# Eleven gathered node blocks instead of ten, and the edge fetches of all dense blocks moved into the first stage

### Which function is being tuned?

```python
x = x + gnn(layernorm(x), edge_index)      # gnn: h = x @ W; norm = dinv[src] * dinv[dst]
                                           #      out = segment_sum(h[src] * norm, dst) + b; PReLU
x = x + ffn(layernorm(x))                  # ffn: route on the mean row, top 2 of 8 experts,
                                           #      gelu(z @ W1 + b1) @ W2 + b2, weighted, + z, layernorm
```

### What does the change do?

Blocks 4, 8, ..., 44 (eleven) are gathered in place of 5, 9, 14, ..., 45 (ten), so 38 blocks are dense in place of 39, and a gathered block is always spread over three dense windows. The raw edges of dense blocks 0 to 2 are fetched as before. Those of the other 35 are fetched by GpSimd ahead of everything else that it does for the blocks, in seven sets of five, into a staging tile with room for two sets, and stored to DRAM; SyncE loads them from there when a buffer is free. The staging tile lies where rows 4 to 8 of the ring are, so that only four rows are gathered before the ring's other five. The identity is added to the diagonal tile of the adjacency by VectorE in place of GpSimd.

```diff
-GFIRST, GCYCLE = (5, 9), 9
+GFIRST, GCYCLE = (4,), 4
+SET = 5
...
+    FIRST_RAW, EARLY_ROWS = 3, 4
+    SETS = [(lo, min(lo + SET, ND)) for lo in range(FIRST_RAW, ND, SET)]
...
+    raw_dram = nc.dram_tensor("raw_dram", (T, ROWS, P * 2), I32, kind="Internal").ap()
...
+        stage = room("stage", [ROWS, 2 * SET, P, 2], I32)
... SyncE
+            def load_edges(i):
+                j = (i - FIRST_RAW) // SET
+                sp.wait_ge(staged[j % 2], j // 2 * 16 + 16)
+                sp.wait_ge(raw_free, i + 1)
+                sp.dma_start(raw[:, i % 2, :, :].rearrange("r p s -> r (p s)"), raw_dram[i, :, :]).then_inc(raw_in[i % 2], 16)
...
+                for i in range(FIRST_RAW + 1, 7):
+                    load_edges(i)
...
+                    if d in DENSE[:ND - 5]:
+                        load_edges(DENSE.index(d) + 5)
... GpSimd
+                def fetch_set(j):
+                    lo, hi = SETS[j]
+                    if j > 1:
+                        pool.wait_ge(staged[j % 2], j // 2 * 16)
+                    for i in range(lo, hi):
+                        fetch_edges(i, stage[:, j % 2 * SET + i - lo, :, :]).then_inc(stage_in[j % 2], 16)
+
+                def store_set(j):
+                    lo, hi = SETS[j]
+                    pool.wait_ge(stage_in[j % 2], 16 * sum(SETS[m][1] - SETS[m][0] for m in range(j % 2, j + 1, 2)))
+                    g.dma_start(raw_dram[lo:hi, :, :].rearrange("b r x -> r b x"),
+                                stage[:, j % 2 * SET:j % 2 * SET + hi - lo, :, :].rearrange("r b p s -> r b (p s)")).then_inc(staged[j % 2], 16)
...
-                    if i + 1 < ND:
-                        add_loop(i + 1)
-                    if i + 4 < ND:
-                        load_edges(i + 4)
...
                     if i == FROM - 2:
-                        for n in range(RING):
+                        for n in range(EARLY_ROWS, RING):
                             gather(n)
...
-                load_edges(3)
-                add_loop(0)
+                for j in range(len(SETS)):
+                    fetch_set(j)
+                    if j:
+                        store_set(j - 1)
+                store_set(len(SETS) - 1)
+                for n in range(EARLY_ROWS):
+                    gather(n)
+                for h in range(2):
+                    pool.wait_ge(staged[h], (len(SETS) + 1 - h) // 2 * 16)
... VectorE
+                def add_loop(i):
+                    dve.wait_ge(bank_kept, i * (STEPS * SG) + (STEPS * SG + SG))
+                    own = adj[i % 2][:, DENSE[i] * P:(DENSE[i] + 1) * P]
+                    v.tensor_tensor(own, own.bitcast(F32), ident[:, :], ALU.add).then_inc(loop_added, 1)
...
                     hot_step(b, k, 2)
+                    add_loop(b - 1)
...
                 x1_stats(T - 2, (T - 2) % 2, 0)
+                add_loop(ND - 1)
```

More of the change, by code:

```diff
@@ L107, in gnn_ffn_kernel @@
     LAST = (ND - 1) % 2
-    assert DENSE[ND - 3:] == [T - 3, T - 2, T - 1] and BY_SP % 2 == 0 and DENSE[FROM + 2] + 1 >= BY_SP <= GATHERED[0] and NGATH % 2 == 0
+    assert DENSE[ND - 3:] == [T - 3, T - 2, T - 1] and BY_SP % 2 == 0 and DENSE[FROM + 2] + 1 >= BY_SP <= GATHERED[0] and NGATH % len(GFIRST) == 0
     def items(i, s):
@@ L245, in gnn_ffn_kernel @@
         lists = room("lists", [P, 2, GCH, 2], I32)
-        room = tenants(RING_AT, TAB_AT)
+        room = tenants(RING_AT, RING_AT + EARLY_ROWS * 2 * D * WORD)
         W = room("W", [P, KD, D + 1])
@@ L254, in gnn_ffn_kernel @@
         pick = room("pick", [ROWS, 2, T])
+        room = tenants(RING_AT + EARLY_ROWS * 2 * D * WORD, RING_AT + RING * 2 * D * WORD)
+        stage = room("stage", [ROWS, 2 * SET, P, 2], I32)
+        room = tenants(RING_AT + RING * 2 * D * WORD, RING_AT + RING * (2 * D + P) * WORD)
         turned_x = room("turned_x", [P, 2, D])
@@ L392, in gnn_ffn_kernel @@
         x1_by_sp = [sem(f"x1_by_sp{k}") for k in range(2)]
+        raw_first = [sem(f"raw_first{i}") for i in range(FIRST_RAW)]
+        stage_in = [sem(f"stage_in{h}") for h in range(2)]
+        staged = [sem(f"staged{h}") for h in range(2)]
         raw_in = [sem(f"raw_in{k}") for k in range(2)]
@@ L558, in load_list @@
                 sp.dma_start(lists[:, m % 2, :, :], pairs.rearrange("e s -> (e s)")[ds(at, 2 * P * GCH)].rearrange("(p c s) -> p c s", c=GCH, s=2)).then_inc(list_in[m % 2], 16)
+            def load_edges(i):
[3 more added lines that the diff above has]
+                sp.dma_start(raw[:, i % 2, :, :].rearrange("r p s -> r (p s)"), raw_dram[i, :, :]).then_inc(raw_in[i % 2], 16)
             with sp.If(is_dense(sp)):
-                for lo, hi in TABLE_PARTS:
+                for part, (lo, hi) in enumerate(TABLE_PARTS):
+                    if part == 4:
+                        load_edges(FIRST_RAW)
                     if lo < HELD:
@@ L685, in _, with fetch_edges, load_edges @@
                 last_row, last_edge = pool.to_reg(T * P - 1), pool.to_reg(2 * EDGES)
[L687 to L692, removed]
+                def fetch_edges(i, to):
+                    return g.indirect_dma_start(
+                        out=to.rearrange("r p s -> r (p s)"), out_offset=None,
                         in_=pairs[0:EDGES + P, :].rearrange("(r p) s -> r (p s)", p=P),
                         in_offset=bass.IndirectOffsetOnAxis(ap=starts[:, DENSE[i]:DENSE[i] + 1], axis=1),
[L695 to L701, removed]
+                        bounds_check=last_edge)
+                def load_edges(i):
+                    pool.wait_ge(raw_free, i + 1)
+                    fetch_edges(i, raw[:, i % 2, :, :]).then_inc(raw_first[i], 16)
+                def fetch_set(j):
[9 more added lines that the diff above has]
+                                stage[:, j % 2 * SET:j % 2 * SET + hi - lo, :, :].rearrange("r b p s -> r b (p s)")).then_inc(staged[j % 2], 16)
                 def gather(n):
@@ L739, in _ @@
                 pool.wait_ge(starts_ready, 1)
-                for i in range(3):
+                for i in range(FIRST_RAW):
                     load_edges(i)
@@ L969, in _ @@
             for at, first in enumerate(GFIRST):
-                half = NGATH // 2
+                half = NGATH // len(GFIRST)
                 last = first + (half - 1) * GCYCLE
@@ L1095, in decode @@
                     source, target = raw[:, k, :, 0], raw[:, k, :, 1]
-                    dve.wait_ge(raw_in[k], b // 2 * 16 + 16)
+                    if b < FIRST_RAW:
+                        dve.wait_ge(raw_first[b], 16)
+                    else:
+                        dve.wait_ge(raw_in[k], (b - FIRST_RAW) // 2 * 16 + 16)
                     v.tensor_scalar(blk_i[:, :], source, P.bit_length() - 1, None, ALU.logical_shift_right).then_inc(decoded, 1)
```

### Where does the old version spend its time?

One profiled execution on the slowest core, in us unless ns is written; L12 is line 12 of the kernel. 1 busy time (PEld: TensorE's weight loads), 2 busy tenths in 40 slices (PEclk: granted clock), 3 DMA queues, 4 the chain that ended last, 5 costly groups with the idle time before them and its releaser, 6 DMA issues.

```text
span 1094.5 us, 21014 instructions
## 1 busy us (share of the span) xinstructions
PE 1069.8 (98%) x6762; PEld 924.5 (84%) x6765; DVE 823.2 (75%) x1951; ACT 675.1 (62%) x1503; POOL 522.8 (48%) x536
## 2 busy tenths in 40 slices
PE   7999999999999999999999999999899999999997
PEld 5787888888888888888888888888699999999997
DVE  7898777878787877868777787877477777677775
ACT  5793565766667666666657666665385564746551
POOL 4102677777757776687667776572101111110111
PEclk9999999999999999999999999999999999999998
DMA  9076455566556655566555665563221111111101
GB/s 286 17 277 230 128 157 166 164 182 172 163 145 178 183 164 165 149 173 189 159 149 166 181 180 152 145 177 92 68 80 59 43 45 43 43 48 38 53 24 34
DMA packets 68438, 144.12 MB, mean 132 GB/s; under 512 B 11076, under 2 KB 36558, under 8 KB 68350
## 3 DMA queue, kind: packets, MB, share of 16 engines
q0 software_dynamic: 31808, 102.34, 32.3%
q1 hardware_dynamic: 36542, 40.66, 11.4%
HBM read 117.30 MB, written 25.67 MB: 131 GB/s over the span
## 4 chain that ended last, share of the span: by engine, by line
PE 93%; DVE 3%; ACT 2%; issue 1%; DMA 0%; DVEq 0%; POOLq 0%; POOL 0%; SPq 0%; PEldq 0%; ACTq 0%
PE banks L1788 40%; PE banks L1765 14%; PE banks L1906 13%; PE banks L1919 13%; PE banks L1806 8%; PE banks L1656 2%; PE banks L1891 1%; PE banks L1753 1%; DVE xstats L839 1%; PE banks L1681 0%; ACT adj L1510 0%; DMA dst_all<-in_dst 0%; PE banks L1646 0%; ACT tab L1447 0%; ACT turned_x L1439 0%
## 5 line engine op out<-in xcount | busy, mean ns | idle before, releaser
L712 POOL DMA_INDIRECT row<-h_table,lists x350 | 397.7, 1136 | 175.0 <-PE banks L1806 89.4
L1788 PE MATMUL banks<-tab,adj 128*128 128x512 f32 x1911 | 464.8, 392 | 1.1 <-ACT adj L1510 1.1
L1788 PEld LDWEIGHTS banks<-tab,adj 128*128 128x128 f32 x1911 | 357.1, 188 | 80.6 <-DVE tab L1011 1.2
L1505 ACT CAST adj<-banks 128x784 fp32r<-128x784 f32 x304 | 232.5, 817 | 239.5 <-PE banks L1765 239.5
L1112 DVE TENSOR_TENSOR hot_src<-iota_src,turned 128x1536 bf16<-128x1536 bf16 x156 | 150.9, 967 | 117.4 <-PE banks L1765 116.6
L1120 DVE TENSOR_TENSOR hot_key<-iota_key,turned 128x588 bf16<-128x588 bf16 (+1 forms) x468 | 208.0, 497 | 0.0
L1765 PEld LDWEIGHTS banks<-hot_key,hot_src 128*128 128x128 bf16 x1824 | 153.5, 145 | 40.4 <-issue 36.3
L1765 PE MATMUL banks<-hot_key,hot_src 128*128 128x147 bf16 (+1 forms) x1824 | 180.7, 248 | 0.6 <-ACT adj L1505 0.6
L1587 ACT ACTIVATE gh<-banks,b1e 128x384 fp32r<-128x384 f32 (+1 forms) x136 | 79.9, 588 | 90.8 <-PE banks L1906 90.6
L1522 ACT ACTIVATE hot_row<-iota,own_dst 128x128 fp32r<-128x128 f32 x350 | 117.8, 406 | 0.0
L1806 PE MATMUL banks<-row,hot_row 128*128 128x512 f32 x350 | 113.9, 427 | 0.0
(11 more groups left out here) (230 smaller groups left out, 1330.3 us busy)
## 6 DMA issues: line engine op xcount, KB each, us to landing
h_table<-tab SPq DMA_DIRECT2D x5, 2048.0 KB, 9.1
x1f<-x_dram POOLq DMA_DIRECT2D x16, 384.0 KB, 3.8
out<-res SPq DMA_DIRECT2D x48, 128.0 KB, 1.7
xin<-in_x SPq DMA_DIRECT2D x45, 128.0 KB, 3.9
x_dram<-x SPq DMA_DIRECT2D x45, 128.0 KB, 2.4
row<-h_table,lists POOLq DMA_INDIRECT x350, 3.7
xs<-in_x SPq DMA_DIRECT2D x2, 1536.0 KB, 13.6
h_table<-tab SPq DMA_DIRECT2D x1, 2304.0 KB, 14.3
```

Source lines behind the costliest of these rows:

```text
L712: g.indirect_dma_start(out=row[:, u, :].bitcast(F32), out_offset=None, in_=h_table, in_offset=bass.IndirectOffsetOnAxis(ap=lists[:, m % 2, ...
L1505: s.copy(adj[k][:, :].rearrange("p (q n) -> p q n", n=P)[:, :, at:at + 2 * GN].rearrange("p q (b n) -> p q b n", b=2), bank_pairs[j][:, :, ...
L1788: last = mm(acc[k][:, :], adj[k][:, q * P:(q + 1) * P], tab[:, q, :], start=(at == 0), stop=(at == T - 1), skip_group_check=True)
```

### What were the times without the change?

| What | Before |
|---|---|
| median of three runs | 1095.93 us |
| profiled execution, its own time | 1095.94 us |
| its span in the trace | 1094.5 us |
| PE busy | 1069.8 us (98%) |
| DVE busy | 823.2 us (75%) |
| ACT busy | 675.1 us (62%) |
| POOL busy | 522.8 us (48%) |
| mean granted TensorE clock | 0.996 |
| GpSimd row gathers, L712 | x350, 397.7 us busy |
| GpSimd fetches of raw edges, L691 | x39, 46.3 us busy |

### What did the forecast say?

TensorE was taken as the bound where the blocks are summed. From 1095.9 us, 7.7 us of saved TensorE work was subtracted and 11 us of waits for late rows added, giving 1099 us, range 1089 to 1105 us.

### Did it help?

New time over old: 1.0216, so slower.

The changed kernel takes 1119.58 us (median of 8 runs, 1119.1 to 1121.6) against 1096.05 us (8 runs): 1.0216 times the time before, 95% interval 1.0205 to 1.0227. The profiled execution took 1119.6 us, its span in the trace is 1118.1 us, 23.6 us more than before.

The account below looks back on a forecast made before the run.

Parts of the forecast that it names:

- the price of these waits: GpSimd ahead of its first row gather: five waits until a store has landed, about 2.8 us each, 14 us.
- A gathered block in place of a dense one saves 7.7 us of TensorE: In the blocks' sums: a gathered block's 36 products are worth 8.2 us; turning one more dense block gathered saves 7.7 us.
- GpSimd's work ahead of the first gather moves its start to 119 to 122 us: At the start: from 52 us, fetches 46.5 us, store issue 5 us, waits 14 us, last landing 2 us precede the gather.
- The fetches with the gaps between them: GpSimd ahead of the first gather: 35 fetches at 0.97 to 1.05 us with 0.30 us between them, 46.5 us.
- TensorE waits about 11 us in all: Over the first 28 gathered rows: TensorE waits about 11 us before GpSimd, at 1.35 to 1.43 us per row, is ahead.
- the forecast's latest: The late end of the predicted start of GpSimd's first row gather, about 122 us.
- Afterwards GpSimd keeps up, and VectorE has room for the identity: In later windows: twelve gathers, 17.2 us, fit under a window of 18.6 us, and VectorE can take the identity.
- Nothing else moves: Whole kernel: the sum holds only 7.7 us saved and 11 us of waits, with no term for other parts.
- the lower end: Strongest opposing case: 1.1 us per fetch, 2.2 us per wait, first gather near 108 us, TensorE hardly waits, 1089 us.

### Why was the prediction wrong?

Forecast were 1099 us, with a range of 1089 to 1105 us; measured were 1119.58 us, 23.6 us more of span than before. The main cause: GpSimd, made to fetch and store the raw edges of 35 blocks first, starts its first row gather at 133.1 us in place of 103.6 us, and TensorE, which wants that row at 121.6 us, then goes at the pace of GpSimd for three windows (a window is the work of one dense block, with the gathered rows that are spread into it). They take 82.0 us where a later three take 55.9 us: 26.0 us lost. In the 133.1 us stand 27.7 us of waits for a store to land; without them the first gather would have started at 105.4 us, an estimate from the same timeline. The step of the prediction that failed is the price of these waits, which it put at 14 us in all. With only ten of the 35 fetches and two of the seven stores the first gather started at 104.3 us and the blocks' sums (from TensorE's first product with the table to its last) took 692.1 us in place of 716.4 us; with the same 35 fetches through three smaller buffers it started at 123.2 us and they took 706.4 us; with the staging and the old ten blocks the kernel still took 1123.66 us.

Point by point:

- **A gathered block in place of a dense one saves 7.7 us of TensorE.** Right in kind, 0.8 us too much: 716.4 - 26.0 = 690.4 us of sums against 697.3 us before, 6.9 us. The kernel with ten of the fetches, less the 1.7 us that its first three windows lose, comes to 690.4 us too, and the one with three buffers, less its 16.1 us, to 690.3 us.
- **GpSimd's work ahead of the first gather moves its start to 119 to 122 us.** The direction was right, the size wrong: 133.1 us. The mis-sized term is "five times GpSimd waits until a store has landed, about 2.8 us". Measured: 7.92, 8.17, 5.80, 2.87 and 2.90 us, 27.7 us in place of 14. The fetches with the gaps between them took 47.6 us where 46.5 us were forecast (most 0.94 us and 0.30 us, one of 4.23 us at 88.2 us). The price of a store had been read from another store at 116 to 120 us, in a quiet stretch, and used from 64 us on; late enough it holds, as the two waits of 2.9 us show. The windows of the changed kernel (columns: busy us and count of PE, PE loads, VectorE, ScalarE, GpSimd, then granted clock, share of the DMA engines, GB/s) set the two apart:

```profile
64.00:68.00 4.00, 4.00 (x28) 3.59 (x27) 3.98 (x10) 4.00 (x13) 1.24 (x2) 1.00 1.03 375
...
88.00:92.00 4.00, 4.00 (x28) 3.17 (x26) 3.71 (x10) 1.70 (x3) 3.79 (x1) 1.00 1.04 394
98.00:104.00 6.00, 5.44 (x39) 4.41 (x38) 5.26 (x13) 3.07 (x4) 0.51 (x1) 1.00 0.63 190
...
110.00:114.00 4.00, 4.00 (x26) 3.29 (x25) 3.32 (x9) 1.70 (x3) 1.23 (x2) 1.00 0.39 89
```

  While SyncE's stores of the table (12,544 KB) fill the DMA engines, a 240 KB store takes 8.4 and 8.6 us to land; at a share of 0.39 it takes 3.3 us. The DMA queues of the changed kernel (packets, MB, share of the 16 engines' time; here SyncE's transfers are on q1 and GpSimd's on q0) show whose work it was, first from 64.54 to 73.16 us, then from 110.56 to 114.11 us:

```profile
q1 hardware_dynamic: 1302, 2.63, 84.0%
q0 software_dynamic: 176, 0.39, 19.1%
...
q0 software_dynamic: 112, 0.30, 37.2%
q1 hardware_dynamic: 34, 0.03, 3.8%
```

  The kernel before had the same full stretch, and its trace could have told it:

```profile
73.00:79.00 6.00, 6.00 (x40) 5.23 (x39) 5.36 (x13) 6.00 (x19) 0.00 (x0) 1.00 1.03 376
```

  That the table's stores are the cause is read from these rows and from when the waits are long; no run took those stores away. The Trainium skill, "DMA: Bandwidth & Descriptors", section "Queues, rings and completion order", says that each DMA engine goes round robin over the queues that have work, a packet at a time. By that rule a small store pays for the busy queue beside it; the landing times of this case, 8.6 us beside the busy queue and 3.3 us without it, agree.
- **TensorE waits about 11 us in all.** It lost 26.0 us: 20.8 us idle, the rest in products at the lower clock. The first gather came 11 to 14 us later than forecast and the loss is 15 us larger, so most of this error is the one above, handed on. A part of it is its own: with three buffers the first gather started at 123.2 us, 1 us past the forecast's latest, and the first three windows lost 16.1 us, 2.1 us of them in a wait for a one-hot tile. The granted clock was 0.50 in the wait (1.2 of 2.4 GHz), and twelve products after it took 4.31 us in place of 2.93. This was not in the sum. But from 133.1 to 200 us GpSimd's timeline has no gaps except its usual 0.30 us and the landings of its stores of finished blocks: it never waited longer than that for TensorE, so the slow products seem to have taken the place of idle time. This is an argument from the trace; with 60 unused products in the long wait the clock fell again within 8 us of their end and the kernel took 1121.83 us, which didn't settle it.
- **Afterwards GpSimd keeps up, and VectorE has room for the identity.** Right. No window after 203.5 us has a wait for a row, and with the identity alone moved the sums took 697.28 us, as before. Taking other work off GpSimd is needed for it: with the eleven blocks alone, edges and identity left to GpSimd, it took 20.3 us for thirteen gathers, an identity and a fetch beside a window of 18.86 us, and that kernel took 1103.35 us. No run parts the edges from the identity here.
- **Nothing else moves** (the sum has no further term). Wrong by 4.75 us, the part behind the last block's sum. VectorE starts on the mean row 2.98 us after its last instruction, released by nothing that the profile shows, TensorE waits 2.50 us there in place of 0.25, its granted clock is 0.50 from 808 to 812 us in place of 1.00, and the next twelve products take 5.02 us in place of 2.81:

```profile
807.28 0.16 DVE L1336 TENSOR_SCALAR zmean<-banks 128x2 f32<-128x2 f32 x1 [2.98 <-issue]
...
807.50 0.25 PE L1775 MATMUL banks<-Wr,zmean 128*1 128x8 f32 x4 [2.50 <-DVE zmean L1336]
807.68 5.02 PE L1791 MATMUL banks<-hot_key,hot_src 128*128 128x512 bf16 x12
```

  The same in the kernel before:

```profile
786.18 0.16 DVE L1288 TENSOR_SCALAR zmean<-banks 128x2 f32<-128x2 f32 x1 [0.73 <-PE banks L1738]
...
786.39 0.24 PE L1727 MATMUL banks<-Wr,zmean 128*1 128x8 f32 x4 [0.25 <-DVE zmean L1288]
786.57 2.81 PE L1743 MATMUL banks<-hot_key,hot_src 128*128 128x512 bf16 x12
```

  These two are 4.5 of the 4.75 us. Moving the identity alone brings the same wait (3.53 us) and 1099.09 us, against 1096.24 us of the kernel before beside it.

The sum as it came out, in span: -6.9 us saved, +26.0 us late rows, +4.75 us behind the sums, -0.3 us ahead of them: +23.6 us. Even with nearly no late row the change wins nothing measurable here: with ten of the 35 fetches the kernel took 1096.12 us against 1096.6 us.

The range of 1089 to 1105 us was too narrow for the same reason: a wait for a store was priced at 2.8 us in the sum and at 2.2 us for the lower end, and nothing was worked out for longer ones.

### What carries over to other kernels?

Price a transfer from a stretch in which the DMA engines are as busy as where it will run: here the same wait was 2.9 us in the quiet stretch and about 8 us beside the bulk stores, and a chain of them on an in-order engine multiplies the error. Work moved into an engine's idle time is free only until that engine's next deadline; count how many microseconds lie between the last of the moved work and the moment when the bound engine wants the first result, since beyond it nearly every microsecond is paid: a first gather 9.9 us earlier made the sums 10.0 us shorter here. And time each part of a change alone: one that leaves its own stretch untouched to the hundredth of a microsecond still cost 3 us elsewhere.

### What did the runs show of the hardware that wasn't expected?

- One GpSimd indirect fetch that took 0.94 us elsewhere took 4.23 us at 88.2 us, while the DMA share was 1.04; with three buffers one at 89.2 us took 5.04 us. The full DMA engines thus seem to hold up the issue of a transfer too, not only its landing.
- VectorE idled 2.98 us ahead of the instruction that computes the mean row, where its code jumps over the branch that wasn't taken of a large conditional; it was 3.53 us with the identity alone moved and 0.73 us in the kernel before; each of the seven kernels that differ from it has such a wait, 2.5 to 3.5 us. A load of instructions would fit, and the traces speak for it. The DMA queues while VectorE is idle there, 804.30 to 807.28 us in the changed kernel and 785.45 to 786.18 us in the kernel before:

```profile
q0 software_dynamic: 75, 0.24, 20.5%
q1 hardware_dynamic: 144, 0.13, 12.7%
q14 instruction: 2, 0.02, 1.3%
...
q0 software_dynamic: 44, 0.15, 58.0%
q1 hardware_dynamic: 43, 0.04, 16.4%
```

  In all seven, packets of 8 KB on the queue that the profile calls instruction start inside the wait, and VectorE starts again 1.4 to 1.6 us after the second has ended; in the kernel before there is none in the wait. The Trainium skill, "Runtime: NRT & Kernel Launch", section "Terms", says that an engine's instructions come from a memory of its own that is refilled in blocks of 16 KiB; two packets of 8 KB agree in size. The profile doesn't say for which engine they are, and no run moved the code alone, so the cause isn't proven.
- With sixty products issued ahead of a wait the granted clock was 1.00 up to 140 us; three idle gaps of 1.0 to 1.2 us with single products between them followed from 136.3 us on, and it was 0.61 from 140 to 144 us.
